# A GRU, attention and feed-forward kernel: the attention product moved into the time steps, the last feed-forward in two halves

### What does this kernel compute?

```python
# x (64, 128, 512): batch, time, features; cond_1024 (64, 512)
def step(h, xs):
    z = sigmoid(xzt + h @ U_z + vz)
    r = sigmoid(xrt + h @ U_r + vr)
    hh = tanh(xht + r * h @ U + vh)
    return (1.0 - z) * h + z * hh              # 128 steps, one after the other
...
attn = block_cumsum(einsum('bsh,oh->bso', states, W) + bias)   # blocks of 512 features
x = x + attn
xs = einsum('bsi,io->bso', x * ys, weight) * d                 # cond: style per batch row
xr = mu_r * xs + (1.0 - mu_r) * xs_prev                        # previous time step
xk = mu_k * xs + (1.0 - mu_k) * xs_prev
out = x + sigmoid(xr @ W_r) * (square(relu(xk @ W_k)) @ W_v)   # gate, key, value
```

### Which lines change?

The states of a window are no longer kept: `now_parts` holds the newest one. Its attention product (`attend`, 48 matmuls of 64 columns) stands beside reset and update of the next step, and VectorE adds it into `att`, which a DMA has filled with x. The order of the window's list becomes step products, one feed-forward tile (or two), candidate, the rest of the tiles; tiles are no longer cut at `front` and `back`. The orders of ScalarE, VectorE, GpSimd and SyncE follow. The first window's attention stays whole (`first_attn`). The last window's feed-forward is computed in two halves of four steps, 256 columns each, of which the first half of `cond` precedes the last state's attention.

```diff
+            def attend(g, s):
+                n = attended(g, s)
+                wait(pe, a_taken, n - 1)
+                pe.wait_ge(h_hi, steps(g, s))
+                step_product(ps_a, "attn", now_parts, h_ready, steps(g, s), a_acc)
...
+            def state_products(g, s):
+                reset_update(g, s)
+                if s > 0:
+                    attend(g, s - 1)
+                elif g > 1:
+                    attend(g - 1, STEPS - 1)
+                else:
+                    weights_split(pe, "attn")
+                    first_attn()
...
-                reset_update(g, 0)
-                ready("attn")
-                attn(q)
+                state_products(g, 0)
                 hidden_proj(g)
                 candidate(g, 0)
...
+                cond(q, 0, every, first)
+                cond(q, 1, every, first)
+                state_products(g, 1)
+                cond(q, 2, every, first)
                 candidate(g, 1)
+                cond(q, 3, every, first)
+                state_products(g, 2)
                 ready("key")
+                key(q, 0, first)
                 candidate(g, 2)
+                key(q, 1, first)
+                state_products(g, 3)
+                key(q, 2, first)
                 candidate(g, 3)
+                key(q, 3, first)
+                state_products(g, 4)
                 ready("gate")
+                gate(q, 0, first)
                 candidate(g, 4)
+                gate(q, 1, first)
+                gate(q, 2, first)
+                state_products(g, 5)
+                gate(q, 3, first)
+                candidate(g, 5)
                 ready("value")
+                value(q, 0, first)
+                value(q, 1, first)
+                state_products(g, 6)
+                value(q, 2, first)
                 candidate(g, 6)
+                value(q, 3, first)
+                state_products(g, 7)
...
             def final(q):
-                attn(q, gru=False)
-                for m in every:
-                    cond(q, m, every, gru=False)
-                for k in every:
-                    key(q, k, every, last=True)
-                for m in every:
-                    gate(q, m, every, last=True)
-                for m in every:
-                    value(q, m, every, last=True)
+                last_cond(q, 0)
+                attend(q, STEPS - 1)
+                last_key(q, 0)
+                last_cond(q, 1)
+                last_gate(q, 0)
+                last_key(q, 1)
+                last_gate(q, 1)
+                last_value(q, 0)
+                last_value(q, 1)
```

On VectorE `take_attended` is new, and the order from step 3 to the last low part of the gate's input becomes:

```diff
+            def take_attended(g, s):
...
+                dve.scalar_tensor_tensor(at_step(att, s), ps_a, unscale[:, i:i + 1], at_step(att, s), ALU.mult, ALU.add)\
+                    .then_inc(a_taken, 1)
...
+                reset(g, 3)
+                update(g, 3)
                 lo_xr(q, 0)
+                take_attended(g, 2)
                 mix_gate(q, 2)
+                new_state(g, 3)
                 lo_xr(q, 1)
...
                 mix_gate(q, 3)
...
                 lo_xr(q, 2)
-                lo_xr(q, 3)
...
-                new_state(g, 3)
                 reset(g, 4)
                 update(g, 4)
+                lo_xr(q, 3)
+                take_attended(g, 3)
                 new_state(g, 4)
```

More of the change, by code:

```diff
@@ L43 @@
 PRODUCTS = ["attn", "hproj", "cond", "key", "gate", "value", "rproj", "zproj"]
+LAST = ["cond", "key", "gate", "value"]
 def gru_ffn_kernel(nc, x, weights, small, bias_row, out):
@@ L241, in load_res, with load_att, store_out @@
             def load_res(g, m):
-                wait(sp, out_stored[m], 16 * g)
                 sp.dma_start(x2[:, m], x[g][:, m]).then_inc(res_in[m], 16)
+            def load_att(g, m):
+                if isinstance(g, int) and g == 1:
+                    sp.wait_ge(acc["attn"], KT)
+                else:
+                    sp.wait_ge(xs_done, tiles(g - 1, m))
+                    sp.wait_ge(x2_done, tiles(g - 1, m))
+                sp.dma_start(att[:, m], x[g][:, m]).then_inc(att_in[m], 16)
+            def store_out(q, m):
+                sp.wait_ge(out_ready, tiles(q, m))
+                sp.dma_start(out[q][:, m], x2[:, m]).then_inc(out_stored[m], 16)
             def load_split(name, home, j):
@@ L280, in _, with window @@
             store_split("key")
-            def window(g, gru=True, proj=True, first=False, last=False):
+            def window(g, first=False):
                 q = g - 1
+                for m in range(KT):
+                    load_att(g, m)
                 if first:
@@ L286, in window @@
                     store_split("gate")
-                    store_split("value")
-                elif not last:
+                else:
                     for j in range(KT):
@@ L296, in window @@
                     load_split("value", HOME["value"], KT - 1)
[L297 to L323, removed]
@@ L324, in window, with next_r @@
-                for m in range(KT):
[L325 to L331, removed]
-                    for m in range(KT):
[L333 to L337, removed]
+                def next_r(j):
+                    sp.wait_ge(acc["gate"], tiles(q, j))
+                    load_split("w_r", HOME["w_r"], j)
@@ new lines, in next_x, with next_z @@
+                def next_x(j):
+                    sp.wait_ge(kact_ready, tiles(q, j))
+                    load_raw(g + 1, j)
+                def next_z(j):
+                    sp.wait_ge(acc["value"], tiles(q, j))
+                    load_split("w_z", HOME["w_z"], j)
+                if first:
+                    sp.wait_ge(split_stored["gate"], 16)
+                next_r(0)
+                next_r(1)
+                next_x(0)
+                next_x(1)
+                next_r(2)
+                next_x(2)
@@ new lines, in window @@
+                next_x(3)
+                if first:
+                    store_split("value")
+                next_r(3)
+                if first:
+                    sp.wait_ge(split_stored["value"], 16)
+                next_z(0)
+                next_z(1)
+                next_z(2)
+                store_out(q, 0)
+                store_out(q, 1)
+                next_z(3)
+                store_out(q, 2)
+                store_out(q, 3)
+                for j in range(KT):
+                    sp.wait_ge(acc["rproj"], tiles(g + 1, j))
+                    load_split("cond", HOME["cond"], j)
@@ new lines, in window, with last_window @@
+                for j in range(KT):
+                    sp.wait_ge(acc["zproj"], tiles(g + 1, j))
+                    load_split("key", HOME["key"], j)
+            def last_window(g):
+                q = g - 1
+                for m in range(KT):
+                    load_att(g, m)
+                for j in range(KT):
+                    sp.wait_ge(acc["hproj"], tiles(g, j))
+                    load_split("gate", HOME["w_h"], j)
+                for j in range(KT):
+                    sp.wait_ge(acc["cond"], tiles(q, j))
+                    load_split("gate", HOME["gate"], j)
+                for j in range(KT - 1):
+                    sp.wait_ge(key_used, (KT - 1) * q + j + 1)
+                    load_split("value", HOME["value"], j)
+                sp.wait_ge(acc["key"], tiles(q, KT - 1))
+                load_split("value", HOME["value"], KT - 1)
+                for j in range(KT):
+                    sp.wait_ge(acc["gate"], tiles(q, j))
+                    load_split("cond", HOME["cond"], j)
+                sp.wait_ge(acc["value"], tiles(q, KT - 1))
+                for j in range(KT):
+                    load_split("key", HOME["key"], j)
+                for m in range(KT):
+                    store_out(q, m)
@@ L339, in _, with final @@
+            def final(q):
+                for j in range(KT):
+                    sp.wait_ge(last_acc["cond"], parts(1, j))
+                    load_split("value", HOME["cond"], j)
+                for h in range(2):
+                    for m in range(KT):
+                        sp.wait_ge(last_out, parts(h, m))
+                        sp.dma_start(half_of(out[q], m, h), half_of(att, m, h)).then_inc(out_stored[m], 16)
             window(1, first=True)
@@ L341, in _ @@
                 window(g)
-            window(WINDOWS - 1, proj=False)
-            window(WINDOWS, gru=False, proj=False, last=True)
+            last_window(WINDOWS - 1)
+            final(WINDOWS - 1)
             for m in range(KT):
-                sp.wait_ge(out_stored[m], 16 * WINDOWS)
+                sp.wait_ge(out_stored[m], 16 * (WINDOWS + 1))
         @block.tensor
@@ L470, in cond, with key @@
                         pe.wait_ge(xs_ready, tiles(q, KT - 1))
[L471 to L474, removed]
+                    pe.wait_ge(taken["hproj"], tiles(q + 1, m))
                     if not first:
-                        arrived("cond", HOME["cond"], m, q, not gru)
```

(296 more changed lines are left out.)

300 lines of the change are left out of this document (167 added, 133 removed).

### What does the profiler show before the change?

The page is one execution under the profiler, slowest core; times in us unless marked ns, Lnnn a source line. Parts: engine busy times, 40 slices in busy tenths (PEclk is TensorE's granted clock), DMA queues, the critical chain, the costliest instruction groups (busy, mean ns, idle before and its releaser), DMA issues.

```text
span 2023.6 us, 56563 instructions
## 1 busy us (share of the span) xinstructions
PE 1988.6 (98%) x24720; PEld 1631.7 (81%) x24720; DVE 1249.3 (62%) x2184; ACT 567.8 (28%) x1092; POOL 451.6 (22%) x446
## 2 busy tenths in 40 slices
PE   8999999999999999999999999999999999999988
PEld 8878878788887878878788787878878788787856
DVE  5777566475765656556475664756656565664753
ACT  3234132141322323123141331413223131231413
POOL 0113104032140311304032040321303122040321
PEclk9999999999999999999999999999999999999989
DMA  7221724345253443524436143452534436243431
GB/s 294 106 105 64 260 65 152 112 130 182 70 166 100 142 151 95 184 78 137 136 118 195 62 155 109 136 168 74 172 95 143 146 97 196 68 140 129 158 95 63
DMA packets 82144, 265.60 MB, mean 131 GB/s; under 512 B 9233, under 2 KB 9361, under 8 KB 79506
## 3 DMA queue, kind: packets, MB, share of 16 engines
q1 hardware_dynamic: 81938, 262.32, 40.1%
HBM read 232.93 MB, written 29.36 MB: 130 GB/s over the span
## 4 chain that ended last, share of the span: by engine, by line
PE 90%; DVE 6%; ACT 1%; issue 1%; DMA 1%; SPq 0%; POOL 0%; DVEq 0%; ACTq 0%; POOLq 0%
PE ps L351 22%; PE ps L353 21%; PE ps L352 21%; PE ps_r L358 8%; PE ps_c L358 8%; PE ps_z L358 8%; DVE hist L1042 1%; DMA raw<-x 1%; DVE work L1039 1%; DVE raw L1114 0%; DVE yy L1126 0%; DVE work L1011 0%; DVE home L1182 0%; PE ps_z L591 0%; DVE x_parts L1082 0%
## 5 line engine op out<-in xcount | busy, mean ns | idle before, releaser
L351 PE MATMUL ps<-x_parts,home 128*128 128x512 f32 (+1 forms) x1072 | 420.4, 392 | 3.7 <-DVE x_parts L1082 2.5
L353 PE MATMUL ps<-x_parts,home 128*128 128x512 f32 (+1 forms) x1072 | 409.4, 382 | 0.0
L352 PE MATMUL ps<-x_parts,home 128*128 128x512 f32 (+1 forms) x1072 | 408.0, 381 | 0.0
L963 POOL TENSOR_TENSOR work<-work 128x256 f32<-128x256 f32 x127 | 101.8, 801 | 1272.8 <-ACT work L686 1272.8
L686 ACT ACTIVATE work<-work 128x256 f32<-128x256 f32 x254 | 105.9, 417 | 735.5 <-DVE work L1011 735.5
L351 PEld LDWEIGHTS ps<-x_parts,home 128*128 128x128 f32 x1072 | 203.0, 189 | 41.1 <-DVE x_parts L1082 2.9
L353 PEld LDWEIGHTS ps<-x_parts,home 128*128 128x128 f32 x1072 | 202.4, 189 | 39.9
L352 PEld LDWEIGHTS ps<-x_parts,home 128*128 128x128 f32 x1072 | 203.1, 189 | 36.1
L358 PEld LDWEIGHTS ps_r<-hist,w_u_r 128*128 128x128 f16 x6096 | 186.1, 98 | 41.5 <-issue 28.8
L351 PE MATMUL ps<-a_parts,home 128*128 128x512 f32 x512 | 209.9, 410 | 3.8 <-DVE a_parts L1082 3.8
L358 PEld LDWEIGHTS ps_c<-rh_parts,w_u_h 128*128 128x128 f16 x6096 | 185.0, 98 | 33.9 <-issue 31.9
(11 more groups left out here) (120 smaller groups left out, 2970.9 us busy)
## 6 DMA issues: line engine op xcount, KB each, us to landing
home<-kept_cond SPq DMA_DIRECT2D x60, 512.0 KB, 4.4
home<-kept_key SPq DMA_DIRECT2D x60, 512.0 KB, 4.7
home<-kept_gate SPq DMA_DIRECT2D x60, 512.0 KB, 3.8
home<-kept_value SPq DMA_DIRECT2D x60, 512.0 KB, 3.8
home<-kept_w_r SPq DMA_DIRECT2D x56, 512.0 KB, 4.1
home<-kept_w_z SPq DMA_DIRECT2D x56, 512.0 KB, 3.9
raw<-x SPq DMA_DIRECT2D x64, 256.0 KB, 4.3
x<-x SPq DMA_DIRECT2D x64, 256.0 KB, 5.8
```

Source lines behind the costliest of these rows:

```text
L351: pe.matmul(ps_tile, w(0, k, m), data[:, 0, k], start=first, stop=False, **group)
L352: pe.matmul(ps_tile, w(0, k, m), data[:, 1, k], start=False, stop=False, **group)
L353: return pe.matmul(ps_tile, w(1, k, m), data[:, 0, k], start=False, stop=last, **group)
L963: pool.tensor_tensor(kept, zg, state, ALU.mult).then_inc(zh_done, 1)
```

### How long did it take before?

| what | value |
|---|---|
| time, median of 3 runs | 2026.71 us (2023.01 to 2028.24) |
| the profiled execution: own time, span | 2025.44 us, 2023.6 us |
| TensorE busy (PE) | 1988.6 us, 98% |
| VectorE busy (DVE) | 1249.3 us, 62% |
| ScalarE busy (ACT) | 567.8 us, 28% |
| GpSimd busy (POOL) | 451.6 us, 22% |
| the chain that ended last | PE 90%, DVE 6%, ACT 1%, issue 1%, DMA 1% |
| PE busy in 1700 to 1825 us | 124.90 of 125.00 us, granted clock 1.00 |
| PE busy in 1825 to 1950 us | 120.64 of 125.00 us, granted clock 0.99 |
| PE busy in 1950 to 2023 us | 61.28 of 73.00 us, granted clock 0.90 |

### What was predicted before the run?

TensorE was taken to bound the repeated windows, so work added to its queue is paid in full. 13 (narrow products) + 27 (gate wait) - 21 (end and step 7) = +19 us, so 2045 us, range 2020 to 2062 us.

### Faster or slower?

Slower: a run takes 4.5% more time than it did.

The changed kernel takes 2116.43 us (median, 2115.43 to 2119.16) against 2026.82 us in the same runs: ratio 1.0449, 95% interval 1.0437 to 1.0462, so 89.6 us slower. The forecast was 2045 us.

What follows compares the result with a forecast made beforehand.

Steps and rivals of the forecast that it cites:

- the narrow attention products: TensorE, all windows: 120 products of 1.41 us (169 us) replace 15 wide ones (156 us), +13 us over the run.
- one new wait at the gate product: Gate product waits for VectorE's last low part, 1.1 us short; with GpSimd's squares 1.8 us per window, 15 times, +27 us.
- the gain at the end: From last state to end: waits of 12 us, slow clock and last state's wait mostly vanish, halves cost 2.5; -19 us.
- The one way to the other side: VectorE reaches the gate's last low part in time, no new wait arises, about 2018 us; faster given 0.22.
- waits around step 7: Around step 7, attention products fill waits of TensorE, about -2 us.
- the three terms together: Narrow products +13 us, against the end and the waits around step 7, together -21 us; without the gate wait.
- The clock after a wait: In the end stretch, TensorE runs at half clock after each wait; about 7 us of slow clock falls mostly away.

### Why was the prediction wrong?

The main cause of the 89.6 us is VectorE's order around the last step of a window. The change moved its reading of the four reset projection tiles behind the state update of step 7. That update waits for the candidate product, which TensorE makes only after the whole reset projection; the update projection in turn needs the banks of PSUM (where TensorE writes its sums) that the reads free. So TensorE waits 3.4 us in each of 14 windows, and then runs slowly for a while: where it was read, 2.95 us at a granted clock of 0.51 (1.2 GHz). Putting the reads back ahead of the state update, and nothing else, won 72.3 us; moving them behind it in the old kernel, and nothing else, cost 72.7 us.

**The sum had no term for this, and that is the step that failed.** It listed the narrow attention products, one new wait at the gate product and the gain at the end, and stopped there: it follows VectorE's new order up to the gate's last low part and no further. Behind that, TensorE's own list is unchanged (reset projection, candidate of step 7, update projection), but VectorE's is not: the old kernel takes the four reset projection tiles and then updates the state of step 7, the changed one updates the state first. From the trace of the kernel before the wait could have been priced: a state update of 2.8 us and the first read of 0.7 us after the candidate product, 3.5 us in all. The one way to the other side that the forecast named was a faster one; it had no further wait, so the range of 2020 to 2062 us missed.

**The narrow products** were priced at 1.41 us each, 13 us over the run and 0.9 us per window. The price held: they start 1.40 to 1.41 us apart. With the reads put back and the gate's last low part moved ahead, so that both waits are gone, a window takes 123.2 us against 122.5 us.

**The wait at the gate product** was forecast with its mechanism: VectorE 1.1 us too late (its terms as rounded add up to 8.0 us and not 8.1), more beside GpSimd's squares, 1.8 us per window, 27 us. The trace shows 1.44 us of wait in all windows but the first. VectorE's reset and update of step 4 took 3.2 us and not the 2.6 us of the forecast, because one operation beside the squares took 1.07 us instead of 0.42 us. Moving the low part ahead won 24.7 us.

**The end** was taken at -19 us, the last wide attention product of 10.4 us being counted in the term of the narrow products, and -2 us more were taken for waits around step 7. The stretch after the last candidate product shrank from 77.0 to 53.3 us, 23.7 us. Of these, 10.4 - 1.4 = 9.0 us are the last wide attention product, which one narrow one replaces there; 14.7 us are left, where 19 were forecast. TensorE stood still 11.3 us less, the halves cost 2.5 us more (384 matmuls at 0.120 us for 192 at 0.227 us), and the remaining 6 us are what the slow clock had taken: the granted clock was 0.89 before and 1.00 after. No run tried the halves and the early attention apart, so this splits the time by what TensorE did and not by which part of the change won it.

**The waits around step 7** were worth more than the 2 us of the forecast. In the kernel before, the last value tile and the start of step 7 lie 3.10 us apart (1815.42 to 1818.52, and so in every window but the first); with both waits removed the same tile takes 2.85 us. Over 14 windows that is 14 x 0.25 = 3.5 us. It fits the run as a whole: up to the end of the last candidate product the kernel with both waits removed is 18.4 us behind the old one (1965.0 against 1946.6 us), where 119 narrow products for 14 wide ones make 119 x 1.41 - 14 x 10.4 = 22 us, so 4 us less than the products alone. What ended the 0.25 us wasn't tried by a run.

That the three terms together, forecast at 13 - 21 = -8 us, came out at -7.9 us is in part luck: the end won about 4 us less than forecast, the waits up to there about 2 us more, and the profiled executions lie only 2018.3 - 2023.6 = -5.3 us apart, where the medians differ by 7.9 us.

**The clock after a wait** was counted only for the end, where the kernel before had shown it. Each new wait of 3.4 us costs it again. In one window looked at closely, the first seven steps from start to start after the wait take 3.03 us (0.60, five of 0.42 to 0.43, 0.30) instead of 7 x 0.227 = 1.59 us, 1.4 us more. Over the 14 windows the 48 matmuls of the update projection take 12.4 to 12.7 us, once 13.9 us, against 11.0 us where the wait is gone: 1.6 us more in the mean. The candidate product before them and the start of the update projection lie 4.98 us apart instead of 1.41 us, 3.6 us more. Together that is the 5.2 us per window that putting the reads back won. The Trainium skill, TensorE: Matmul & The Clock Gate, section "Wait — 56ns, not 53.3ns?", gives 426.7 ns from start to start for 512 columns at the low clock and 215.7 ns at the high one. The trace agrees with the first in the slow stretch of the float32 projection (0.427 us) and with the second for the half-precision attention product (0.216 us); the float32 projection needs 0.227 us at full clock.

Measured by the runs, the 89.6 us are 72.3 us of late reads and 24.7 us of the late low part, less 7.4 us that all the rest of the change wins.

### What carries over to other kernels?

Where an engine with a fixed order frees the buffers of another, look for an entry ahead of the reads that must wait for something the other engine makes after the buffers were filled. Here VectorE sat idle for 10.3 us while the four tiles came ready one after the other, and the entry ahead of their reads got its input only when TensorE already wanted the banks back. For each engine whose order a diff touches, go through its whole repeated list to the last line, and ask of each entry what it waits for and who waits for the next one; TensorE's own list can be unchanged there. Where a saturated TensorE is made to stand still, look in the trace for a wait of that length and what followed it: here the waits of 3.4 us brought a slow clock behind them, and those of 1.44 us didn't.

### What did the runs show of the hardware?

- A wait of 3.4 us was followed by 2.95 us at a granted clock of 0.51; after the wait of 1.44 us at the gate product the matmuls came 0.23 us apart from the second one on. So the longer wait cost 5.2 us per window (72.3 / 14), not 3.4 us.
- The first float32 matmul of 512 columns behind a narrow half-precision product started 0.31 us ahead of the next one, where the others are 0.23 us apart: 0.08 us for each change from narrow products to a tile.
- Halving the columns of a float32 product did not halve its time: matmuls of 256 columns start 0.120 us apart in the last feed-forward, those of 512 columns 0.227 us apart, so two halves cost 6% more than one whole (0.240 against 0.227 us).
- 48 narrow matmuls of 64 columns took 1.41 us, 0.029 us each. The Trainium skill, TensorE: Matmul & The Clock Gate, section "Wait — 56ns, not 53.3ns?", puts a full-clock matmul at N / 2.4 GHz plus about 2.5 ns. Estimated from that page, 64 columns take 29.2 ns, which the trace bears out.
